# A graph layer: four banks for pairs of edge tiles, and one bank summed a whole group at a time

### What does this kernel compute?

```python
ea  = edge_attr @ w_e + b_e                  # 131072 x 64 by 64 x 256
msg = relu(x[src] + ea)
agg = segment_sum(msg, dst, num_segments=8192)
t = x + agg
h_local = bn(relu(t @ w1 + b1) @ w2 + b2 + x)
h_attn  = bn(attention(x, blocks of 32 nodes, 4 heads) @ out_w.T + out_b + x)
out = h_local + h_attn
out = bn3(out + relu(out @ m_w1 + m_b1) @ m_w2 + m_b2)
return layernorm(x + out)
```

### What does the change do?

The pairs go round four banks and all groups use one. The sums of a group's four pairs are made together, in every odd turn, where before the sums of two pairs were made in every turn. Both seeds of the next turn come ahead of the high parts (on VectorE ahead of the low parts) of this one; before, one came ahead and one behind. The high and low parts have eight slots each, and not six. The edge bias is added to x in sixteen parts with the bias read from SBUF, where it was done in sixteen half parts with the bias read from PSUM. Some waits of TensorE that only the last blocks had are now there for all blocks.

```diff
-NM = 6
+NM = 8
...
-XB = 8
+XB = 16
...
-        k.EA, k.G = k.bank[0:3], k.bank[3:5]
+        k.EA, k.G = k.bank[0:4], k.bank[4]
...
             def seed(q):
                 act.wait_ge(s_xg[q % NX], 32 * (q // NX + 1))
-                act.wait_ge(s_ml, q - 2)
-                nc.scalar.copy(EA[q % 3][:, :], xg[:, q % NX, :]).then_inc(s_seed, 1)
+                act.wait_ge(s_ml, q - 3)
+                nc.scalar.copy(EA[q % 4][:, :], xg[:, q % NX, :]).then_inc(s_seed, 1)
...
             def copy_agg(n):
-                act.wait_ge(s_seg, 4 * n + 4)
-                nc.scalar.copy(k.agg[:, :], G[n % 2][:, 0:C]).then_inc(s_agg, 1)
+                act.wait_ge(s_seg, n + 1)
+                nc.scalar.copy(k.agg[:, :], G[:, 0:C]).then_inc(s_agg, 1)
...
-                if XB_PAIR <= a + 2 < NP:
-                    seed(a + 2)
-                if a < NP:
-                    high(a)
-                if b < NP:
-                    high(b)
-                if XB_PAIR <= b + 2 < NP:
-                    seed(b + 2)
+                for q in (a + 2, b + 2):
+                    if XB_PAIR <= q < NP:
+                        seed(q)
+                for q in (a, b):
+                    if q < NP:
+                        high(q)
...
-            def sum_pair(q):
-                n, j = q // PG, q % PG
-                if q == NP - 4:
+            def sum_group(n):
+                if n == NG - 1:
                     pe.wait_ge(s_ml, NP)
-                for two in range(2):
+                    pe.wait_ge(s_added, n)
+                else:
+                    pe.wait_ge(s_oh, n + 2)
+                for tile in range(TG):
+                    q, two = PG * n + tile // 2, tile % 2
                     for half in (mh, ml):
-                        ins = nc.tensor.matmul(G[n % 2][:, 0:C], onehot[:, n % 2, 2 * j + two, :],
+                        ins = nc.tensor.matmul(G[:, 0:C], onehot[:, n % 2, tile, :],
                                                half[:, q % NM, two * C:(two + 1) * C],
-                                               start=j == 0 and two == 0 and half is mh,
-                                               stop=j == PG - 1 and two == 1 and half is ml)
+                                               start=tile == 0 and half is mh,
+                                               stop=tile == TG - 1 and half is ml)
                 ins.then_inc(s_seg, 1)
...
-                if 2 <= turn < ND + 2:
-                    sum_pair(2 * turn - 4)
-                    sum_pair(2 * turn - 3)
+                if turn % 2 == 1 and 3 <= turn <= 2 * NG + 1:
+                    sum_group(turn // 2 - 1)
```

More of the change, by code:

```diff
@@ L28 @@
 NX = 8
-NM = 6
+NM = 8
 NEA = 3
 AHEAD = 3
-XB = 8
+XB = 16
 XB_ROWS = N // XB // P
-XB_PAIR = 2 * XB * PG + 16
+XB_PAIR = XB * PG + 16
 SLACK = 2
@@ L48 @@
 TURNS = LAST_START + NODE_TURNS
+EA_PE = XB_PAIR // PG + 1
 def nodes_in(turn):
@@ L155, in program @@
         s_seg, s_agg, s_aggT, s_added = (sem(n) for n in (
-            "s_pair_summed", "s_agg_copied", "s_agg_transposed", "s_agg_added"))
+            "s_group_summed", "s_agg_copied", "s_agg_transposed", "s_agg_added"))
+        s_oh = sem("s_onehot_made")
         s_pre = [sem(f"s_agg_preloaded_{n}") for n in range(2)]
@@ L231, in _ @@
                     load_ea(turn // 2 + 2)
-                m = turn // 4
-                if turn % 4 == 3 and m < XB:
-                    sp.wait_ge(s_xadd, 2 * m + 2)
+                m = turn // 2
+                if turn % 2 == 1 and m < XB:
+                    sp.wait_ge(s_xadd, m + 1)
                     sp.dma_start(xb_parts[m, :, :, :], k.xrow[:, m % 2, :, :]
                                  ).then_inc(s_xbst[m % 2], 16)
-                if turn % 4 == 1 and 2 <= m + 1 < XB:
+                if turn % 2 == 1 and 2 <= m + 1 < XB:
                     load_part(m + 1)
@@ L321, in seed @@
                 act.wait_ge(s_xg[q % NX], 32 * (q // NX + 1))
-                act.wait_ge(s_ml, q - 2)
-                nc.scalar.copy(EA[q % 3][:, :], xg[:, q % NX, :]).then_inc(s_seed, 1)
+                act.wait_ge(s_ml, q - 3)
+                nc.scalar.copy(EA[q % 4][:, :], xg[:, q % NX, :]).then_inc(s_seed, 1)
             def high(q):
                 act.wait_ge(s_prod, q // 2 + 1)
-                nc.scalar.activation(mh[:, q % NM, :], EA[q % 3][:, :], ACT.Relu
+                nc.scalar.activation(mh[:, q % NM, :], EA[q % 4][:, :], ACT.Relu
                                      ).then_inc(s_mh, 1)
             def copy_agg(n):
-                act.wait_ge(s_seg, 4 * n + 4)
-                nc.scalar.copy(k.agg[:, :], G[n % 2][:, 0:C]).then_inc(s_agg, 1)
+                act.wait_ge(s_seg, n + 1)
+                nc.scalar.copy(k.agg[:, :], G[:, 0:C]).then_inc(s_agg, 1)
             def biased(to, of, bias, func):
@@ L340, in attention @@
             def attention(i, step):
-                if step == 0:
-                    act.wait_ge(s_xT[i % 3], 16 * (i // 3 + 1))
                 if step == 4:
@@ L410, in _ @@
                 n = turn // 2 + 1
-                if turn % 2 == 0 and 2 <= n < NG:
+                if turn % 2 == 0 and EA_PE <= n < NG:
                     act.wait_ge(s_ea[n % NEA], 16 * (n // NEA + 1))
@@ L434, in seed @@
                 dve.wait_ge(s_xg[q % NX], 32 * (q // NX + 1))
-                if q < 3:
+                if q < 4:
                     dve.wait_ge(s_set, 1)
                 else:
-                    dve.wait_ge(s_ml, q - 2)
+                    dve.wait_ge(s_ml, q - 3)
                 nc.vector.tensor_tensor(
-                    EA[q % 3][:, :].rearrange("p (t c) -> p t c", c=C),
+                    EA[q % 4][:, :].rearrange("p (t c) -> p t c", c=C),
                     k.be_rows[:, :].unsqueeze(1).to_broadcast([P, 2, C]),
@@ L446, in _ @@
             dve.wait_ge(s_ident, 4)
-            for n in range(2):
-                ins = nc.vector.tensor_copy(G[n][:, 2 * P:3 * P], k.iota[:, :])
-            step_of(ins)
+            step_of(nc.vector.tensor_copy(G[:, 2 * P:3 * P], k.iota[:, :]))
             nc.vector.memset(k.eps[:, :], LN_EPS)
@@ L452, in _ @@
             dve.wait_ge(s_ber, 16)
-            for n in range(2):
-                ins = nc.vector.tensor_copy(G[n][:, 3 * P:4 * P], k.be_rows[:, n * P:(n + 1) * P])
-            step_of(ins)
             seed(0)
@@ L534, in low @@
                 dve.wait_ge(s_mh, q + 1)
-                nc.vector.scalar_tensor_tensor(ml[:, q % NM, :], EA[q % 3][:, :], 0.0,
+                nc.vector.scalar_tensor_tensor(ml[:, q % NM, :], EA[q % 4][:, :], 0.0,
                                                mh[:, q % NM, :].bitcast(fp32), ALU.max,
@@ L539, in add_be @@
             def add_be(n):
-                m, half = n // 2, n % 2
-                dve.wait_ge(s_xrow[m % 2], 16 * (m // 2 + 1))
-                part = k.xrow[:, m % 2, :, half * P:(half + 1) * P]
+                dve.wait_ge(s_xrow[n % 2], 16 * (n // 2 + 1))
+                part = k.xrow[:, n % 2, :, :]
                 nc.vector.tensor_tensor(
-                    part, G[half][:, 3 * P:4 * P].unsqueeze(1).to_broadcast([P, XB_ROWS, P]), part,
-                    ALU.add).then_inc(s_xadd, 1)
+                    part, k.be_rows[:, :].unsqueeze(1).to_broadcast([P, XB_ROWS, C]), part, ALU.add).then_inc(s_xadd, 1)
             def make_onehot(n):
@@ L550, in make_onehot @@
                     onehot[:, n % 2, :, :],
-                    G[n % 2][:, 2 * P:3 * P].unsqueeze(1).to_broadcast([P, TG, P]),
+                    G[:, 2 * P:3 * P].unsqueeze(1).to_broadcast([P, TG, P]),
                     k.rel[:, n, :].unsqueeze(2).to_broadcast([P, TG, P]),
-                    ALU.is_equal)
+                    ALU.is_equal).then_inc(s_oh, 1)
             def add_agg(n):
@@ L567, in add_agg @@
                 nc.vector.tensor_tensor(window,
-                                        G[n % 2][:, 0:C].rearrange("p (c n) -> p c n", n=P),
+                                        G[:, 0:C].rearrange("p (c n) -> p c n", n=P),
                                         window, ALU.add).then_inc(s_added, 1)
@@ L652, in _ @@
                 a, b = 2 * turn, 2 * turn + 1
[L653 to L660, removed]
+                for q in (a + 2, b + 2):
+                    if q < XB_PAIR:
+                        seed(q)
+                for q in (a, b):
+                    if q < NP:
+                        low(q)
                 n = turn // 2
@@ L664, in _ @@
                         add_agg(n - 2)
-                    if n < 2 * XB:
+                    if n < XB:
                         add_be(n)
@@ L702, in products @@
                 n, h = d // 2, d % 2
-                if h == 0 and n < 2:
-                    pe.wait_ge(s_ea[n], 16)
+                if h == 0 and n < EA_PE:
+                    pe.wait_ge(s_ea[n % NEA], 16 * (n // NEA + 1))
                 if 2 * d < XB_PAIR:
@@ L712, in products @@
                         at = (2 * h + two) * P
```

(15 more changed lines are left out.)

### What does the profiler show before the change?

The page is one execution under the profiler, slowest core; times in us unless marked ns, Lnnn a source line. Parts: engine busy times, 40 slices in busy tenths (PEclk is TensorE's granted clock), DMA queues, the critical chain, the costliest instruction groups (busy, mean ns, idle before and its releaser), DMA issues.

```text
span 1362.1 us, 22516 instructions
## 1 busy us (share of the span) xinstructions
PE 1269.3 (93%) x8242; PEld 1024.2 (75%) x8242; DVE 912.4 (67%) x1766; ACT 759.7 (56%) x1617; POOL 978.1 (72%) x1032
## 2 busy tenths in 40 slices
PE   2777999999999999999999999999999999999997
PEld 1556777877777787777778777777877777787786
DVE  4888998666667666666666666766566676666652
ACT  0233344666666666666666666666666666666652
POOL 6777777777777777777777777777777777777700
PEclk6898999999999999999999999999999999999999
DMA  9687675555555555455555555555555555554511
GB/s 339 197 279 227 237 224 170 168 157 150 171 175 160 174 168 154 152 174 170 166 169 172 140 164 175 165 171 167 168 153 160 174 161 174 169 152 144 159 42 47
DMA packets 107344, 232.89 MB, mean 171 GB/s; under 512 B 21728, under 2 KB 46560, under 8 KB 105184
## 3 DMA queue, kind: packets, MB, share of 16 engines
q0 software_dynamic: 49152, 134.28, 33.6%
q1 hardware_dynamic: 56640, 93.87, 20.3%
q10 hardware_dynamic: 1440, 3.29, 0.7%
HBM read 206.19 MB, written 25.17 MB: 170 GB/s over the span
## 4 chain that ended last, share of the span: by engine, by line
PE 77%; DVE 15%; issue 3%; DMA 2%; ACT 2%; DVEq 1%; SPq 0%; ACTq 0%
PE both L683 23%; PE bank L725 17%; PE bank L713 16%; PE bank L683 12%; DVE mx L578 4%; DVE ml L535 3%; DVE dif L582 3%; PE bank L799 2%; PE both L777 2%; DVE bank L439 2%; PE both L853 2%; PE bank L734 1%; DVEq L556 1%; ACT bank L323 1%; DMA aggT<-in_xT_dram 1%
## 5 line engine op out<-in xcount | busy, mean ns | idle before, releaser
L297 POOL DMA_INDIRECT xg<-xb_dram,srcs x864 | 818.1, 947 | 263.6 <-issue 240.9
L327 ACT ACTIVATE mh<-bank 128x512 fp32r<-128x512 f32 x512 | 277.7, 594 | 445.5 <-PE bank L713 445.5
L535 DVE SCALAR_TENSOR_TENSOR ml<-bank,mh 128x512 fp32r<-128x512 f32 x512 | 329.7, 685 | 199.9 <-ACT mh L327 198.8
L713 PE MATMUL bank<-we,ea 64*128 64x256 f32 x2048 | 295.1, 407 | 69.1 <-DVE bank L439 45.1
L323 ACT COPY bank<-xg 128x512 f32<-128x512 f32 x432 | 255.8, 592 | 111.2 <-DVE ml L535 110.4
L713 PEld LDWEIGHTS bank<-we,ea 64*128 64x128 f32 x2048 | 178.8, 188 | 154.7 <-DVE bank L439 50.4
L725 PE MATMUL bank<-mh,onehot 128*128 128x256 f32 x1024 | 283.3, 309 | 0.0
L725 PEld LDWEIGHTS bank<-mh,onehot 128*128 128x128 f32 x1024 | 194.6, 190 | 85.2 <-issue 85.1
L725 PE MATMUL bank<-ml,onehot 128*128 128x256 f32 x1024 | 256.4, 283 | 0.0
L297 POOL DMA_INDIRECT xg<-in_x_dram,srcs x160 | 159.0, 994 | 55.5 <-issue 45.4
L725 PEld LDWEIGHTS bank<-ml,onehot 128*128 128x128 f32 x1024 | 195.5, 191 | 0.1
(11 more groups left out here) (101 smaller groups left out, 1386.2 us busy)
## 6 DMA issues: line engine op xcount, KB each, us to landing
ea<-in_ea_dram SPq DMA_DIRECT2D x128, 256.0 KB, 3.5
xg<-xb_dram,srcs POOLq DMA_INDIRECT x864, 2.8
xT<-in_xT_dram SPq DMA_DIRECT2D x32, 256.0 KB
aggT<-in_xT_dram SPq DMA_DIRECT2D x32, 256.0 KB, 3.8
xrow<-in_x_dram SPq DMA_DIRECT2D x8, 1024.0 KB, 7.1
xb_dram<-xrow SPq DMA_DIRECT2D x8, 1024.0 KB, 4.8
oT_dram<-oT SPq DMA_DIRECT2D x32, 256.0 KB
xn<-in_x_dram SPq DMA_DIRECT2D x32, 256.0 KB, 4.7
```

The source lines that it names most:

```text
L297: pool.indirect_dma_start(xg[:, q % NX, n * C:(n + 1) * C], None, t["x"] if q < XB_PAIR else k.xb_dram[:, :], bass.IndirectOffsetOnAxis(k. ...
L327: nc.scalar.activation(mh[:, q % NM, :], EA[q % 3][:, :], ACT.Relu).then_inc(s_mh, 1)
L535: nc.vector.scalar_tensor_tensor(ml[:, q % NM, :], EA[q % 3][:, :], 0.0, mh[:, q % NM, :].bitcast(fp32), ALU.max, ALU.subtract).then_inc(s ...
L713: ins = nc.tensor.matmul(EA[(2 * d + pair) % 3][:, two * C:(two + 1) * C], ea[rows, n % NEA, at:at + P], k.we[rows, :], start=False, stop= ...
```

### What were the times without the change?

| | before |
|---|---|
| time, median of 3 (lowest to highest) | 1366.31 us (1363.75 to 1366.86) |
| profiled execution: its time / its span | 1364.19 us / 1362.1 us |
| TensorE busy | 1269.3 us, 93% |
| VectorE busy | 912.4 us, 67% |
| ScalarE busy | 759.7 us, 56% |
| GpSimd busy | 978.1 us, 72% |

### What was predicted before the run?

The prediction took GpSimd's gapless gathers to cap the gain, though TensorE looked like the bound. It summed 1366 - 6 (lag behind the last gather) - 6 (early gathers) = 1354 us, range 1343 to 1366.

### Did it help?

The edit cost 5.6% of the run time.

| | before | after |
|---|---|---|
| time, median of 8 (lowest to highest) | 1365.94 us (1363.75 to 1366.86) | 1441.86 us (1440.22 to 1442.36) |
| after / before, 95% interval | | 1.0556 (1.0545 to 1.0568) |
| span of the profiled execution | 1362.1 us | 1438.2 us |
| mean granted clock of TensorE | 0.982 | 0.952 |
| TensorE busy | 1269.3 us | 1300.5 us |

The account below looks back on a forecast made before the run.

Parts of the forecast that it names:

- the named risk: Odd turns: ScalarE stands at the copy of the sums, TensorE starves in even turns; 0.1 us per group, 1379 us; slower: 0.13.
- The saving on TensorE: Some 13 us from 128 fewer runs of sums, plus shrinking 22.9 us waits for seeds after 200 us; about 30 us.
- cap the gain: Edge part: GpSimd's gapless gathers, 1.25 us each until just before 1300 us, limit the gain whatever TensorE saves.
- The two gains of 6 us: About 6 us from less lag behind the last gather, and 6 us from more gathers in the first 200 us.
- The lag behind the last gather: Last seed starts 7 us or more after the last gather can have landed; a faster TensorE removes about 6 us.
- more gathers in the first 200 us: Start: 148 gathers issued, 12 fewer than later, as VectorE's seeds free slots late; looser order of the same work gives 6 us.

### Why was the prediction wrong?

**The main cause.** Once per block of eight turns TensorE's sums of a group waited for VectorE, 2.33 us in each of the 27 blocks from 286 us on. After 19 of these waits the clock then fell to its lower level for 3.4 us; where the whole fall lay on the sums, 16 of them took 3.54 us for 2.17 us. A block took 39.9 us before, 41.2 us with the wait alone and 42.7 us on average with the fall of the clock behind it. These 27 blocks lost about 61 of the 76 us (eight times 1.2 and 19 times 2.7); the rest was lost in the first 286 us, where the sums waited for VectorE for 27.5 us more. With two orders changed, the attention scores ahead of the sums on TensorE and the one-hot ahead of the low parts on VectorE, and all else of the change in place, the kernel took 1364.87 us. So that lateness of VectorE, with the clock that fell behind it, is the whole loss.

**How the wait comes about.** In the sixth of a block's eight turns VectorE takes the maximum of the scores and the difference, 3.4 us, and then, as work of the next turn, makes two low parts, the addition to the node sums and the next one-hot, another 2.7 us. The same work held TensorE up before the change, by a shorter way: a low part and a seed came late behind it, and the products waited 0.88 us once per block. Four banks closed that way, and two things of the change opened the longer one. Summing a whole group in one odd turn puts the scores behind 16 sums and not 8, and leaves the next turn on TensorE without any sums to cover VectorE's time. And the one bank ties the next sums to that VectorE work, because the addition reads the bank and the one-hot reads its index row from it. With the scores alone put first the kernel took 1384.98 us. With the two banks put back alone it took 1397.75 us, and the same VectorE work held up a seed there; with both it took 1366.46 us. So neither the one bank nor the summing by groups costs anything that shows, at the pace of the gathers, where the scores come first and the one-hot comes early enough.

The Trainium skill, "PSUM — Partial Sum Buffer", section "PSUM bank collisions raise a hardware error", states that two engines may not use one bank in the same partitions at the same time, even at disjoint columns. No run here shows a collision; by that rule the wait couldn't simply be dropped, and the runs moved the work that it waits for.

**The step that failed: what a group's sums wait for.** The prediction priced what the change takes away from TensorE and named only one new risk, that ScalarE would stand at the copy of the sums, at 0.1 us a group. It didn't follow the new wait that stands in the diff, for the one-hot of the next group, back to VectorE's order in that turn. It put that wait at nothing without a reason. The wait took 2.33 us a block of four groups, and 1.5 us more where the clock fell, against the 0.4 us a block that the named risk was given, and it came from VectorE. ScalarE did stand longer at the copy, 216 us in all for 5 us, but moving the scores ahead of the sums, which makes it stand longer in that turn, took 57 us off.

**The clock was not in the sum.** In the block shown the granted clock was 0.50, the level of 1.2 GHz, in the 3.1 us behind the 2.3 us without work. Filling the wait with ten matmuls that compute nothing kept it at 1.00 from 200 us on and took 32 us off (1409.64 us), with the lateness of VectorE still there. The length of the wait alone doesn't tell when the clock falls: it stayed up after eight of the 27 waits of 2.33 us and, with the two banks put back, fell after three of 27 waits of 2.01 us. What decides it no run shows.

**What was right.** The saving on TensorE was put at about 30 us: 13 us for 128 fewer runs of sums, which still begin 0.22 us ahead of their second sum, and most of 22.9 us of waits for ScalarE's seeds, which are gone from the list after 200 us. The books close: TensorE waited 90.8 us more for the one-hot and 45.4 us less for seeds (68.9 us before, those of VectorE at the start among them, and 23.5 us after), and was busy for 31.2 us more, since it lost more by the clock than the fewer runs saved. That makes 76.6 us, and the span grew by 76.1 us. And the gathers do cap the gain: with the two orders changed the kernel ran at their old pace of 160 in 200 us, its seeds waited 182.6 us for gathers to land, and it stopped at 1364.87 us, 1 us below the kernel before.

**The two gains of 6 us.** The lag behind the last gather did shrink once the two orders were changed: the last seed started 3.6 us after the last gather's start (1306.7 and 1303.1 us), where it had been 10.4 us (1307.5 and 1297.1 us). The other one, more gathers in the first 200 us, had the wrong sign: 143 were issued, for 148 before, in the change as in the run with both orders changed, whose last gather started 6.0 us later than before. That took back what the lag gave. The prediction took VectorE's work there as the same, but the edge bias is now read from SBUF. Before, 15 gathers began inside an addition of this bias, and each took 0.94 or 0.95 us; in the changed kernel 19 did, and nine of them took 1.10 to 1.84 us. The mean of the 160 early gathers rose from 994 to 1047 ns. No run put this read back alone, so it isn't shown that this is the whole of it.

### What carries over to other kernels?

When a change makes a wait stricter or shares one buffer where there were two, read back from the new wait along the engine that releases it, and lay that engine's in-order work of the same turn beside the work of the waiting engine; an engine at 63% can be late in one turn of eight. Work that another engine needs early (scores here) goes ahead of a batch whose result is needed later, and gathering work into larger batches moves everything that stands behind them. And before counting savings on the busiest engine, look for an engine that issues without a gap: here the gathers' 1.25 us each would have taken nearly all of the gain in any case.

### What did the runs show of the hardware?

Waits of TensorE between full-speed work were followed by 3.4 us at a granted clock of 0.50 in 19 of 27 cases at 2.33 us, in 3 of 27 at 2.01 us (two banks put back), and in none of 28 at 1.56 to 1.92 us (scores first); with both orders changed one of 1.85 us was. So no length in between is shown to be safe. Ten matmuls in the wait (2.50 us) made the whole kernel 32 us faster.

Reading the one-hot's index row from SBUF and not from PSUM left VectorE's instruction at 1.21 us (1.29 us at most) but made the gathers slower, 1004 for 946 ns in the mean: a gather that began inside it ended some 0.82 us after it (1.67 and 2.00 us long, for example). With the row in PSUM no gather from 250 us on that began inside a one-hot took over 1.0 us. The Trainium skill, "SBUF — State Buffer", section "🔬 SBUF: two separate sides", states that a VectorE instruction with two SBUF inputs and a GpSimd instruction that reads SBUF exclude each other on a shared pair of ports. The trace agrees for the gathers: of that instruction only the place of one input had changed. The one-hots themselves were lengthened by 0.08 us at most.
